# Four graph layers on eight cores: head products scaled per group and added on GpSimd, the last graph's third-layer products with stationary weights, another order

## Chip, cores and metric

One Trainium2 chip. The kernel runs on 8 cores, each with 4 of the 32 graphs and without exchange. The time is in device microseconds (us) of the slowest core.

## What is computed

Four graph layers follow one another, each with a residual and a layer norm. A graph has 256 nodes of 128 features and an adjacency matrix `adj`. Cut to what matters:

```python
# layer 0: 8 heads of width 128
fp     = (x @ fc_w + fc_b)                       # values of 8 heads
attn_h = softmax(leaky_relu(q_h + k_h.T + (1 - adj) * -1e9, 0.01))
x = norm(x + sigmoid(concat_h(attn_h @ fp_h) @ fp_w + fp_b + x))
# layer 1
h = relu(((1 + eps) * x + adj @ x) @ W1 + b1);   x = norm(x + h @ W2 + b2)
# layer 2
h = silu(rmsnorm((eps * x + adj @ x) @ W1 + b1) * w);  x = norm(x + h @ W2 + b2)
# layer 3: 4 heads of width 32
h = x @ W;  attn_h = softmax(where(adj > 0, leaky_relu(e_i + e_j, 0.2), -9e15))
x = norm(x + concat_h(attn_h @ h_h))
```

## The kernel before

All programs are written out by hand: for each engine, `ORDER` lists the steps as `graph:step/part`, and the engine works through its list in order. A step waits for the semaphores of those that feed it; steps on different engines overlap as far as the lists and the waits allow. There are four graphs (0 to 3), and most buffers come in two, for even and odd graphs. The eight PSUM banks are dealt out to TensorE's steps in turn: the step eight places later in TensorE's list takes the same bank, and `claim` waits until the earlier step's product has been read.

In layer 0 the products with `fp_w` are folded into the values, so a head's product has the width of the output (128 columns), with one more column for the sum of the weights: `attend` (L523) writes `GV = 129` columns for each head. The heads come in the groups 0 to 2, 3 to 5 and 6 to 7, and each group in two blocks of nodes, so a graph has six `attend` units; unit 0 and 1 are group 0, and so on. The path of a graph through layer 0:

- `rows0` (TensorE, L484), `kmax0`, `offsets0`, `logits0` (VectorE, L896 to L920), `exponentials0` (ScalarE), `split0` (two subtractions, VectorE L929 and L932 or GpSimd L1175 and L1178);
- for each pair of heads `spread0` (TensorE, L493), `edges0` (ScalarE, L726, four activations 128x256 into `Wt`) and `weights0` (VectorE, L974, four in-place operations with `limit`);
- `attend` on TensorE, then `head_sum` on VectorE for a group: two reciprocals of the weight sums (L987), and for each head and block one operation (L996) that multiplies the product in PSUM by the reciprocal and adds it to `zsum`, so 16 for a graph, each waiting for the one before it on the same block;
- `tanh0` (ScalarE, L744), `residual0` (GpSimd L1143 or VectorE L948), `moments/T` (VectorE), `rsqrt/T` (GpSimd, four small operations up to L1166), `norm/T` (ScalarE, L738).

Then layer 1 begins with `aggregate1` (TensorE, L535), which also needs `own_terms` of GpSimd (L1120). Layers 1 and 2 run through `sum1`, `hidden1`, `relu1`, `project1`, `residual1`, `moments/C`, `rsqrt/C`, `norm/C`, `aggregate2`, `sum2`, `hidden2`, `squares`, `gate` (L1043), `rms`, `tanh2`, `silu`, `turn_silu`, `project2`, `residual2`, `moments/D`, `rsqrt/D`, `norm/D`.

Layer 3 has `weights3` (VectorE, L974 again), then `attend3` (TensorE, L607), where the values are stationary and the product comes out with features in partitions; `out3_T` (ScalarE, L664) copies it, `turn_out3` (TensorE, L618) transposes it, and `normalise3` (VectorE, L1072 and L1074) divides by the sums. `residual3`, `moments/F`, `rsqrt/F`, `norm/F` and the store end a graph. `DIRECT` is empty. `FILLERS` puts products of zeros (L473) in front of some of TensorE's steps.

## Time and profile before

| | us |
|---|---|
| median of 3 runs | 138.95 |
| lowest and highest run | 137.79, 150.65 |
| the profiled execution | 138.74 |
| its span (slowest core, core 2) | 137.0 |
| spans of the eight cores | 134.1 to 137.0 |

The span goes from a core's first instruction to its last; 1.74 us of the profiled execution lie outside it. PE is TensorE, PEld its weight loads, DVE VectorE, ACT ScalarE, POOL GpSimd. A group's busy time is that of the union of its instructions, so it can be less than count times mean, as neighbours on an engine overlap a little. Each row on idle time names who ended it, as the profile infers it from semaphores.

### The profile page before, as it was taken

Reading aid. Unit: us, or ns where it says so; the run is one execution under the profiler, and the core shown is the slowest. Engines: PE = TensorE matmul, PEld = TensorE weight load, DVE = VectorE, ACT = ScalarE, POOL = GpSimd, SP = SyncE. Lnnn points to the kernel's source line nnn. Section 1 sums busy time; section 2 is a strip of 40 time slices with the busy share of each in tenths; the row PEclk is TensorE's granted clock in tenths of the full one; section 3 lists DMA queues with packets and bytes.
Section 4 is the critical chain, followed back from the end, with each engine's and each line's share of the span. In section 5 each row is a group of like instructions: output and inputs, shape, how many; then the busy total and the mean of one; then the engine's idle time right before and its main releaser. Section 6 shows DMA issues by size and latency. Waiting matters only on the chain.

```text
span 137.0 us, 2675 instructions; the slowest of 8 cores (134.1 to 137.0 us)
## 1 busy us (share of the span) xinstructions
PE 118.4 (86%) x761; PEld 89.6 (65%) x766; DVE 120.5 (88%) x411; ACT 93.0 (68%) x227; POOL 55.5 (41%) x94
## 2 busy tenths in 40 slices
...
GB/s 128 197 317 264 291 187 23 0 2 0 0 0 5 0 0 2 0 5 2 0 0 5 0 0 2 2 0 5 0 0 0 0 5 0 0 2 38 0 38 77
DMA packets 4573, 5.47 MB, mean 40 GB/s; under 512 B 336, under 2 KB 3920, under 8 KB 4560
## 3 DMA queue, kind: packets, MB, share of 16 engines
...
q8 instruction: 6, 0.10, 0.3%
...
## 4 chain that ended last, share of the span: by engine, by line
PE 44%; DVE 38%; issue 7%; POOL 4%; ACT 3%; POOLq 1%; another core or an unknown queue 0%; DVEq 0%
DVE Wt L974 15%; PE bank L523 14%; PE bank L510 10%; DVE zsum L996 4%; DVE x L1026 4%; PE bank L493 3%; PE bank L535 3%; PE bank L634 3%; PE bank L484 2%; DVE gate L1043 2%; DVE tanh L1050 2%; PE bank L553 1%; PE bank L437 1%; PE bank L562 1%; DVE kmax L896 1%
## 5 line engine op out<-in xcount | busy, mean ns | idle before, releaser
L726 ACT ACTIVATE Wt<-bank,minus_E,E 128x256 f32<-128x256 f32 x96 | 46.4, 584 | 4.7 <-PE bank L493 4.5
L974 DVE SCALAR_TENSOR_TENSOR Wt<-Wt,E,limit 128x256 f32<-128x256 f32 x96 | 45.0, 534 | 0.1
L523 PE MATMUL bank<-G,Wt 128*128 128x129 f32 x256 | 33.1, 286 | 1.3 <-ACT Wt L726 1.2
L523 PEld LDWEIGHTS bank<-G,Wt 128*128 128x128 f32 x256 | 31.7, 200 | 2.8 <-ACT Wt L726 1.3
L510 PE MATMUL bank<-Wp,xT 128*128 128x512 f32 x32 | 16.0, 618 | 0.3 <-ACT Wp L643 0.3
L996 DVE SCALAR_TENSOR_TENSOR zsum<-bank,rden,zsum 128x128 f32<-128x128 f32 x56 | 15.5, 343 | 0.3
L493 PE MATMUL bank<-row_R,select 72*128 72x256 bf16 x48 | 9.1, 294 | 2.9 <-DVE logs L920 2.9
L1143 POOL TENSOR_TENSOR x_twice<-zsum,x_twice 128x256 f32<-128x256 f32 x3 | 2.4, 804 | 19.2 <-ACT zsum L744 19.2
L664 ACT COPY G<-bank 128x512 f32<-128x512 f32 x16 | 9.3, 619 | 0.7 <-PE bank L510 0.6
L607 PE MATMUL bank<-Wt,V 128*64 128x256 f32 x64 | 9.3, 389 | 0.2
L510 PEld LDWEIGHTS bank<-Wp,xT 128*128 128x128 f32 x32 | 5.9, 203 | 4.7 <-issue 3.6
L763 ACT ACTIVATE tanh<-bank 128x512 f32<-128x512 f32 x8 | 4.8, 597 | 5.9 <-PE bank L563 4.9
L579 PEld LDWEIGHTS bank<-late_sb,silT 128*128 128x128 f32 x64 | 7.6, 191 | 1.8 <-ACT silT L664 1.0
L579 PE MATMUL bank<-late_sb,silT 128*128 128x128 f32 x64 | 7.9, 275 | 0.8 <-ACT silT L664 0.8
L493 PEld LDWEIGHTS bank<-row_R,select 72*128 72x128 bf16 x48 | 4.7, 102 | 5.9 <-DVE logs L920 3.1
L562 PE MATMUL bank<-late_sb,agg2T 128*128 128x512 f32 x16 | 8.4, 604 | 0.1
L1109 POOL TENSOR_SCALAR limit<-adjT 128x512 bf16<-128x512 f32 x3 | 1.9, 638 | 15.9 <-DMA adjT<-adjT 15.9
L769 ACT ACTIVATE tanh<-gate,half_rms 128x512 f32<-128x512 f32 x8 | 5.6, 722 | 3.5 <-POOL half_rms L1209 3.5
L1120 POOL TENSOR_TENSOR own<-adjT,own_share 128x256 f32<-128x256 f32 x8 | 6.4, 822 | 2.4 <-PE bank L535 2.4
L607 PEld LDWEIGHTS bank<-Wt,V 128*64 128x64 f32 x64 | 4.8, 136 | 3.4 <-DVE Wt L974 1.5
L535 PE MATMUL bank<-own,x 128*128 128x128 f32 x32 | 6.2, 279 | 0.0
L1043 DVE TENSOR_TENSOR gate<-bank,rows_sb 128x512 f32<-128x512 f32 x8 | 5.4, 678 | 0.3 <-ACT tanh L763 0.3
...
## 6 DMA issues: line engine op xcount, KB each, us to landing
...
```

The source lines that it names most:

```text
L493: mm = pe.matmul(out_bank[:, k * N:(k + 1) * N], select[:, h:h + 1].broadcast_to([QROWS, P]), upper_half(row_R[s][g % 2][:, :]), start=Tru ...
L510: pe.matmul(out_bank[:, :], xT[g][:, m * P:(m + 1) * P], Wp[:, 512 * half:512 * half + 512], start=True, stop=True).then_inc(sig.val_done, 1)
L523: mm = pe.matmul(out_bank[:, k:k + GV], Wt[p][:, m, h, n * P:(n + 1) * P], G[p][:, m, h, :], start=m == 0, stop=m == NB - 1)
L535: mm = pe.matmul(out_bank[:, n * P:(n + 1) * P], src[g % 2][:, m, :], block_mn, start=m == 0, stop=m == NB - 1)
L562: pe.matmul(out_bank[:, :], agg2T[g % 2][:, b * P:(b + 1) * P], W21, start=True, stop=False)
L579: mm = pe.matmul(out_bank[:, b * P:(b + 1) * P], silT[g % 2][:, b, j, :], W22[:, j, :], start=j == 0, stop=j == HID2 // P - 1)
L607: mm = pe.matmul(out_bank[k * HALF:(k + 1) * HALF, c * N:(c + 1) * N], V3[g % 2][:, m, h, :], Wt3[g % 2][:, m, h, :], start=m == 0, stop=m ...
L664: nc.scalar.copy(dst, src).then_inc(ready, 1)
L726: nc.scalar.activation(weight_buffer[s][p][:, m, h, :], bank(g, f"spread{s}", c)[:, k * N:(k + 1) * N], ACT.Relu, scale=E[s][p][:, m, h:h ...
L974: nc.vector.scalar_tensor_tensor(out=w, in0=w, scalar=E2[s][p][:, m, h:h + 1], in1=limit[g][:, m, :], op0=ALU.add, op1=ALU.min).then_inc(s ...
L996: nc.vector.scalar_tensor_tensor(out=zsum[p][:, n, :], in0=products[n][:, h - lo, 0:P], scalar=rden[p][:, n, h:h + 1], in1=(x_bias if h == ...
L1043: nc.vector.tensor_tensor(gate[g % 2][:, b, :], bank(g, "hidden2", b)[:, :], RMSW, ALU.mult).then_inc(sig.gate_done[b], 1)
```

## The change

`DIRECT` becomes `(3,)`, `head_sum` is taken apart, and all four orders are other ones.

- VectorE keeps the reciprocals, as `rden`. The scaling is a step `head_scale` for a group: on VectorE two operations (one for each block) of 128x384 that read the PSUM bank and the reciprocals, and write the scaled products into `Wt`, whose weights have been used by then; on ScalarE one activation 128x128 for each head and block. VectorE scales groups 0 and 1 of graphs 0 to 2 and group 0 of graph 3, ScalarE the other five (22 activations). A bank of `attend` is free when `head_scale` has read it.
- GpSimd adds the heads: `add_early` (one addition of 128x768 and three of 128x256) after groups 0 and 1, `add_late` (two of 128x256) after group 2; each waits for the one before it. `tanh0` waits for `add_late`, and graphs 2 and 3's `edges0`, which overwrite `Wt`, for the additions of graphs 0 and 1.
- For graph 3 `attend3` takes the weights as stationary operand, 16 products of 33 columns that come out with nodes in partitions; its `out3_T` and `turn_out3` are gone, and `normalise3` reads the product.
- Moved between engines: graph 0's `split0`, `limits` of graph 1, `bias2` of graphs 1 and 2 and `residual3` of graph 1 from VectorE to GpSimd; graph 3's `split0`, graph 2's `residual0` and `bias1` from GpSimd to VectorE. `bias_terms` comes in four parts that follow one another. Six filler products in layer 3 take the place of eight.

The diff, cut; of the orders only the new lists around what the text speaks of:

```diff
 ...
 NBLOCKS = 2
-DIRECT = ()
+DIRECT = (3,)
 GROUPS = ((0, 3), (3, 6), (6, 8))
+HEAD_SUMS = 6
 ...
     scalar="""
 ...
+        0:offsets0 0:value_weights/1 0:value_weights/0 0:exponentials0 0:values/2 0:factors0 0:values/1 1:exponentials0
+        0:values/0 0:edges0/0 0:edges0/1 0:values/3 1:values/2 0:bias_high 0:edges0/2 1:values/1 0:bias_middle
+        1:values/0 0:edges0/3 1:factors0 2:exponentials0 1:values/3 1:edges0/1 3:exponentials0 1:edges0/0 1:edges0/2
+        1:edges0/3 2:values/1 0:head_scale/2 2:values/3 2:values/0 2:factors0 2:values/2 0:tanh0 2:edges0/0 2:edges0/1
+        0:norm/T 2:edges0/3 2:edges0/2 3:values/3 0:sum1 3:values/1 1:head_scale/2 0:relu1 3:values/0 3:values/2
+        1:tanh0 3:factors0 3:edges0/1 3:edges0/0 1:norm/T 3:edges0/3 1:sum1 3:edges0/2 1:relu1 0:sum2 2:head_scale/2
+        0:squares/0 2:tanh0 0:squares/1 3:head_scale/1 2:norm/T 0:tanh2/0 2:sum1 1:sum2 3:head_scale/2 2:relu1
+        0:tanh2/1 3:tanh0 1:squares/0 1:squares/1 0:silu_T/1 0:silu_T/0 3:norm/T 3:sum1 2:sum2 1:tanh2/1 3:relu1
+        1:tanh2/0 0:x3_T 1:silu_T/0 2:squares/0 1:silu_T/1 2:squares/1 2:tanh2/0 3:sum2 2:tanh2/1 0:factors3
+        0:exponentials3 3:squares/1 0:values3 3:squares/0 1:x3_T 2:silu_T/1 2:silu_T/0 3:tanh2/1 3:tanh2/0 0:edges3/1
+        3:silu_T/0 3:silu_T/1 1:factors3 1:values3 1:exponentials3 0:edges3/0 2:x3_T 1:edges3/1 0:out3_T
 ...
     vector="""
 ...
+        0:qk_weights 0:kmax0 0:bias_terms/0 0:bias_terms/1 0:bias_terms/2 0:bias_terms/3 0:logits0 1:kmax0 1:offsets0
+        1:logits0 2:kmax0 0:weights0/0 2:offsets0 2:logits0 0:qk3_weights 0:weights0/1 3:kmax0 0:bias0 3:offsets0
+        0:weights0/2 1:split0 3:logits0 0:rden/0 0:weights0/3 0:head_scale/0 0:rden/1 0:head_scale/1 1:weights0/1
+        0:rden/2 1:weights0/0 3:split0 1:weights0/3 1:weights0/2 1:rden/0 0:moments/T 1:head_scale/0 2:weights0/0
+        1:rden/1 1:head_scale/1 2:weights0/1 1:rden/2 2:weights0/2 2:weights0/3 1:residual0 0:residual1 1:moments/T
+        2:rden/0 0:moments/C 2:head_scale/0 3:weights0/1 2:rden/1 0:norm/C 2:head_scale/1 3:weights0/0 2:rden/2
+        3:weights0/2 1:residual1 3:weights0/3 1:moments/C 2:residual0 3:rden/0 2:moments/T 1:norm/C 3:rden/1
+        3:head_scale/0 0:gate/1 0:gate/0 0:silu/0 2:bias1 3:rden/2 0:silu/1 3:moments/T 2:residual1 0:bias2 2:moments/C
+        1:gate/0 0:residual2 2:norm/C 1:gate/1 0:moments/D 1:silu/1 0:norm/D 1:silu/0 3:residual1 3:moments/C 0:kmax3
 ...
+        3:offsets3 0:moments/F 3:logits3 1:weights3/0 2:weights3/1 2:weights3/0 1:normalise3 3:weights3/0 0:norm/F
+        1:moments/F 2:normalise3 3:weights3/1 2:residual3 1:norm/F 2:moments/F 3:normalise3 3:residual3 3:moments/F
+        2:norm/F 3:norm/F""",
     gpsimd="""
 ...
+        0:split0 0:limits 0:own_terms 0:bias_rest 0:x_terms 1:limits 2:split0 0:add_early 2:limits 0:add_late
+        0:residual0 1:own_terms 0:rsqrt/T 1:x_terms 0:bias1 1:add_early 3:limits 1:add_late 0:rsqrt/C 1:rsqrt/T
+        2:x_terms 3:x_terms 2:add_early 1:bias1 2:add_late 2:own_terms 1:rsqrt/C 0:rms 2:rsqrt/T 3:add_early 3:add_late
+        3:residual0 3:own_terms 3:rsqrt/T 2:rsqrt/C 1:rms 3:bias1 1:bias2 0:rsqrt/D 2:bias2 3:rsqrt/C 2:rms 3:bias2
+        1:rsqrt/D 3:rms 2:rsqrt/D 1:split3 3:rsqrt/D 2:split3 0:residual3 3:split3 0:rsqrt/F 1:residual3 1:rsqrt/F
 ...
-    0:fold_qk=3 0:rows0=2 2:spread3/1=8"""
+    0:fold_qk=3 0:rows0=2 2:rows3=2 3:turn_K3=4"""
 ...
         if name == "attend":
-            return [(self.head_added, heads_added(g, UNITS[args[0]][0]))]
+            group = UNITS[args[0]][0]
+            engine = next(e for e in ("vector", "scalar") if (g, "head_scale", (group,)) in program(e))
+            return [(self.heads_scaled[engine], count(engine, "head_scale", g, group))]
 ...
+        def scaled(g, heads):
+
+            return Wt[g % 2][:, :, heads, 0:P]
 ...
                     pe.wait_ge(sig.V3_ready, g + 1)
+                    if g in DIRECT:
+                        for h in range(H3):
+                            pe.wait_ge(sig.weight_ready[3], part_count("vector", "weights", 3, g, h))
+                            for n in range(NB):
+                                k = (n * H3 + h) * GV3
+                                for m in range(NB):
+                                    mm = pe.matmul(out_bank[:, k:k + GV3], Wt3[g % 2][:, m, h, n * P:(n + 1) * P],
+                                                   V3[g % 2][:, m, h, 0:GV3], start=m == 0, stop=m == NB - 1)
+                        mm.then_inc(sig.direct_done, 1)
+                        return
 ...
+                def head_scale(g, group):
+
+                    p, (lo, hi) = g % 2, GROUPS[group]
+                    act.wait_ge(sig.rden_ready, count("vector", "rden", g, group))
+                    for n in range(NB):
+                        for h in range(lo, hi):
+                            k = (h - lo) * GV
+                            last = nc.scalar.activation(scaled(g, h)[:, n, :], bank(g, "attend", UNITS.index((group, n)))[:, k:k + P],
+                                                        ACT.Copy, scale=rden[p][:, n, h:h + 1])
+                    last.then_inc(sig.heads_scaled["scalar"], 1)
 ...
-                def head_sum(g, group):
+                def rdens(g, group):
 
                     p, (lo, hi) = g % 2, GROUPS[group]
                     units = [UNITS.index((group, n)) for n in range(NB)]
-                    products = [bank(g, "attend", u)[:, 0:(hi - lo) * GV].rearrange("p (h e) -> p h e", e=GV) for u in units]
                     dve.wait_ge(sig.attn_done, max(count("tensor", "attend", g, u) for u in units))
-                    if lo == 0 and g >= 2:
-                        dve.wait_ge(sig.y["T"], g - 1)
+                    if g >= 2:
+                        for engine in ("vector", "scalar"):
+                            if (g - 2, "head_scale", (group,)) in program(engine):
+                                dve.wait_ge(sig.heads_scaled[engine], count(engine, "head_scale", g - 2, group))
+                    for n, u in enumerate(units):
+                        sums = bank(g, "attend", u)[:, 0:(hi - lo) * GV].rearrange("p (h e) -> p h e", e=GV)[:, :, P]
+                        last = nc.vector.reciprocal(rden[p][:, n, lo:hi], sums)
+                    last.then_inc(sig.rden_ready, 1)
+
+                def head_scale(g, group):
+
+                    p, (lo, hi) = g % 2, GROUPS[group]
+                    dve.wait_ge(sig.rden_ready, count("vector", "rden", g, group))
                     for n in range(NB):
-                        last = nc.vector.reciprocal(rden[p][:, n, lo:hi], products[n][:, :, P])
-                    last.then_inc(sig.rden_ready, 1)
-                    dve.wait_ge(sig.rden_ready, count("vector", "head_sum", g, group))
-                    if lo == 0:
-                        dve.wait_ge(sig.x_bias_ready, g + 1)
-                    for h in range(lo, hi):
-                        for n in range(NB):
-                            if h > 0:
-                                dve.wait_ge(sig.head_added, sum_before(g, h, n))
-                            nc.vector.scalar_tensor_tensor(
-                                out=zsum[p][:, n, :], in0=products[n][:, h - lo, 0:P], scalar=rden[p][:, n, h:h + 1],
-                                in1=(x_bias if h == 0 else zsum)[p][:, n, :], op0=ALU.mult,
-                                op1=ALU.add).then_inc(sig.head_added, 1)
-
-                def sum_before(g, h, n):
-
-                    group = next(k for k, (lo, hi) in enumerate(GROUPS) if lo <= h - 1 < hi)
-                    return heads_added(g, group) - NB * (GROUPS[group][1] - h) - (NB - 1 - n)
+                        products = bank(g, "attend", UNITS.index((group, n)))[:, 0:(hi - lo) * GV]
+                        last = nc.vector.tensor_tensor(scaled(g, slice(lo, hi))[:, n], products.rearrange("p (h e) -> p h e", e=GV)[:, :, 0:P],
+                                                       rden[p][:, n, lo:hi].unsqueeze(2).broadcast_to([P, hi - lo, P]), ALU.mult)
+                    last.then_inc(sig.heads_scaled["vector"], 1)
 ...
-                    products = bank(g, "turn_out3")[:, :].rearrange("p (k e) -> p k e", e=HALF)
+                    if g in DIRECT:
+                        products = bank(g, "attend3")[:, 0:NB * H3 * GV3].rearrange("p (k e) -> p k e", e=GV3)
+                    else:
+                        products = bank(g, "turn_out3")[:, :].rearrange("p (k e) -> p k e", e=HALF)
                     den = rden3[p][:, :, :].rearrange("p b h -> p (b h)")
-                    dve.wait_ge(sig.out3_done, g + 1)
+                    if g in DIRECT:
+                        dve.wait_ge(sig.direct_done, 1)
+                    else:
 ...
+
+                    nc.gpsimd.tensor_tensor(dst, a, b, ALU.add).then_inc(sig.heads_added, 1)
+                    pool.wait_ge(sig.heads_added, HEAD_SUMS * g + k)
+
+                def add_early(g):
+
+                    wait_scaled(g, 0, 1)
+                    z = scaled(g, slice(0, 3))
+                    add_heads(g, 1, z, z, scaled(g, slice(3, 6)))
+                    pool.wait_ge(sig.x_bias_ready, g + 1)
+                    add_heads(g, 2, z[:, :, 1], z[:, :, 1], x_bias[g % 2][:, :, :])
+                    add_heads(g, 3, z[:, :, 0], z[:, :, 0], z[:, :, 2])
+                    add_heads(g, 4, z[:, :, 0], z[:, :, 0], z[:, :, 1])
+
+                def add_late(g):
+
+                    wait_scaled(g, 2)
+                    z = scaled(g, slice(0, H0))
+                    add_heads(g, 5, z[:, :, 6], z[:, :, 6], z[:, :, 7])
+                    if g >= 2:
+                        pool.wait_ge(sig.y["T"], g - 1)
+                    add_heads(g, 6, zsum[g % 2][:, :, :], z[:, :, 6], z[:, :, 0])
 
                 def residual0(g):
 ...
```

## Rows read from the trace of the kernel before

**Rows 1.** page, busy us, share of the span and instructions of each engine

```profile
PE 118.4 (86%) x761; PEld 89.6 (65%) x766; DVE 120.5 (88%) x411; ACT 93.0 (68%) x227; POOL 55.5 (41%) x94
```

**Rows 2.** spans and mean granted TensorE clocks of cores

```profile
core 2: 137.0 us, clock 0.963
core 3: 136.4 us, clock 0.950
...
core 7: 135.9 us, clock 0.961
```

**Rows 3.** busy us by stretch, core 2: length, engines (instructions), clock, DMA, GB/s

```profile
20.00:33.00 13.00, 8.76 (x61) 7.06 (x60) 12.45 (x32) 9.97 (x24) 8.19 (x10) 0.94 0.04 12
...
60.00:80.00 20.00, 19.95 (x159) 18.42 (x159) 19.68 (x75) 11.45 (x28) 10.93 (x19) 1.00 0.01 2
...
97.00:131.00 34.00, 27.92 (x186) 18.35 (x188) 32.45 (x100) 26.30 (x69) 13.58 (x20) 1.00 0.02 5
```

**Rows 4.** busy us by stretch, core 0

```profile
20.00:33.00 13.00, 10.28 (x72) 8.11 (x71) 12.72 (x37) 12.10 (x28) 6.32 (x8) 1.00 0.03 8
```

**Rows 5.** timeline of PE, core 2: start, length, line, idle before and releaser

```profile
22.90 4.87 PE L523 MATMUL bank<-G,Wt 128*128 128x129 f32 x36 [1.25 <-ACT Wt L726]
...
32.25 1.03 PE L493 MATMUL bank<-row_R,select 72*128 72x256 bf16 x4 [2.91 <-DVE logs L920]
```

**Rows 6.** timeline of PE, core 2, at 85 us

```profile
85.41 0.46 PE L535 MATMUL bank<-own,x 128*128 128x128 f32 x2
```

**Rows 7.** timeline of PE, core 4, at 32 and at 83 us

```profile
32.38 0.63 PE L493 MATMUL bank<-row_R,select 72*128 72x256 bf16 x4 [1.46 <-POOL row_R L1178]
...
82.98 0.46 PE L535 MATMUL bank<-own,x 128*128 128x128 f32 x2
```

**Rows 8.** timeline of DVE, core 2, around 30 us

```profile
29.88 0.25 DVE L987 RECIPROCAL rden<-bank 128x3 f32<-128x3 f32 x2
...
31.72 0.47 DVE L920 TENSOR_SCALAR logs<-bank,offset 104x256 f32<-104x256 f32 x1
```

**Rows 9.** costliest groups by line: shapes and count, busy us, mean ns, idle before

```profile
L974 DVE SCALAR_TENSOR_TENSOR Wt<-Wt,E,limit 128x256 f32<-128x256 f32 x96 | 45.0, 534 | 0.1
...
L996 DVE SCALAR_TENSOR_TENSOR zsum<-bank,rden,zsum 128x128 f32<-128x128 f32 x56 | 15.5, 343 | 0.3
...
L1043 DVE TENSOR_TENSOR gate<-bank,rows_sb 128x512 f32<-128x512 f32 x8 | 5.4, 678 | 0.3 <-ACT tanh L763 0.3
...
L738 ACT ACTIVATE x<-x_twice,shift,rstd_T 128x128 f32<-128x128 f32 x8 | 3.5, 498 | 0.6 <-POOL shift L1166 0.6
...
L1196 POOL TENSOR_TENSOR x1b<-x,rows_sb 128x256 f32<-128x256 f32 x4 | 2.9, 730 | 1.5 <-ACT x L738 1.5
...
L1074 DVE TENSOR_TENSOR out<-bank,rden 128x256 f32<-128x256 f32 x4 | 1.7, 424 | 0.1
...
L1182 POOL TENSOR_TENSOR Wt<-rows_sb,bias_rows 128x512 f32<-128x512 f32 x1 | 1.2, 1152 | 0.0
```

**Rows 10.** instructions of L974: shortest, median and longest in ns

```profile
L974 DVE SCALAR_TENSOR_TENSOR Wt<-Wt,E,limit x96: 465/477/1379, 18.6 to 127.7; 128x256 f32<-128x256 f32 x96
```

**Rows 11.** timeline of POOL, core 2, around 80 us

```profile
79.08 1.65 POOL L1120 TENSOR_TENSOR own<-adjT,own_share 128x256 f32<-128x256 f32 x2 [2.36 <-PE bank L535]
81.30 0.73 POOL L1143 TENSOR_TENSOR x_twice<-zsum,x_twice 128x256 f32<-128x256 f32 x1 [0.56 <-ACT zsum L744]
```

**Rows 12.** chain that ended last, in order of time: start, length

```profile
79.64 1.14 DVE zsum L996 x4
...
82.06 0.49 DVE stats_T L1011 x2
82.55 0.23 DVE mv_T L1014 x2
```

**Rows 13.** timeline of PE, core 3, last stretch

```profile
124.98 0.63 PE L618 MATMUL bank<-ident,out3T 128*128 128x128 f32 x4 [1.80 <-ACT out3T L664]
```

**Rows 14.** timeline of DVE, core 3, last stretch

```profile
130.46 0.21 DVE L1072 RECIPROCAL rden<-bank 128x8 f32<-128x8 f32 x1 [1.30 <-PE bank L618]
```

More of the change, by code:

```diff
@@ L99 @@
-    gpsimd="""
-        0:limits 2:limits 0:x_terms 1:x_terms 0:own_terms 0:bias_rest 2:split0 0:residual0 1:own_terms 0:rsqrt/T
-        3:split0 0:bias1 3:limits 1:rsqrt/T 2:x_terms 0:rsqrt/C 3:x_terms 1:bias1 2:residual0 2:own_terms 2:rsqrt/T
-        2:bias1 1:rsqrt/C 0:rms 3:own_terms 3:residual0 3:rsqrt/T 2:rsqrt/C 1:rms 3:bias1 0:rsqrt/D 3:rsqrt/C 2:rms
-        1:rsqrt/D 3:rms 3:bias2 2:rsqrt/D 1:split3 3:rsqrt/D 2:split3 0:residual3 3:split3 0:rsqrt/F 1:rsqrt/F
+        0:fold_qk 0:rows0 0:fold_values/1 0:fold_values/0 1:rows0 0:values/2 0:turn_K0 0:values/1 0:values/0
@@ new lines @@
+        2:attend/1 2:attend/2 3:spread0/0 3:spread0/3 2:attend/3 3:spread0/2 2:attend/4 2:attend/5 1:aggregate1
+        0:aggregate2 1:hidden1 3:attend/0 1:project1 0:hidden2/1 0:hidden2/0 3:attend/3 3:attend/1 3:attend/2
+        1:aggregate2 3:attend/4 3:attend/5 2:aggregate1 2:hidden1 0:turn_silu/0 1:hidden2/1 1:hidden2/0 0:turn_silu/1
+        2:project1 0:project2 3:aggregate1 2:aggregate2 3:hidden1 2:hidden2/0 3:project1 0:turn_x3 1:turn_silu/1
+        1:turn_silu/0 0:rows3 2:hidden2/1 1:project2 3:aggregate2 0:values3 0:turn_K3 3:hidden2/1 3:hidden2/0 1:turn_x3
@@ L195, in __init__ @@
         self.out3_done, self.sum3_done, self.out3_read = new("out3_done"), new("sum3_done"), new("out3_read")
+        self.direct_done = new("direct_done")
         self.out_stored = each("out_stored", 2)
@@ L229, in count @@
     return named.index((g, part)) + 1
-def heads_added(g, group):
-    done = 0
-    for graph, name, args in program("vector"):
-        if name == "head_sum":
-            done += NBLOCKS * (GROUPS[args[0]][1] - GROUPS[args[0]][0])
-            if (graph, args) == (g, (group,)):
-                return done
 def parts(g, s, c):
@@ L1086, in _ @@
                     weights0=lambda g, c: weights(g, 0, c), weights3=lambda g, c: weights(g, 3, c),
-                    head_sum=head_sum, moments=moments, norm=norm, residual1=residual1, gate=gates, silu=silu, residual2=residual2, normalise3=normalise3,
+                    rden=rdens, head_scale=head_scale, moments=moments, norm=norm, residual1=residual1, gate=gates, silu=silu, residual2=residual2, normalise3=normalise3,
                     qk_weights=qk_weights, qk3_weights=qk3_weights,
```

81 lines of the change are left out of this document (33 added, 48 removed).

## Prediction

> **What bounds the kernel now.** The page's first part comes first: VectorE is busy 120.5 us of the span and TensorE 118.4, ScalarE 93.0, GpSimd only 55.5 [rows 1]. An average hides stages, so the table by stretches is next. From 20 to 33 us TensorE works 8.76 of 13.00 us on the slowest core and VectorE 12.45: VectorE's list sets the pace [rows 3]. From 60 to 80 us TensorE works 19.95 of 20.00, and GpSimd 10.93 [rows 3]. From 97 to 131 us VectorE is the bound again, 32.45 of 34.00, with TensorE at 27.92 [rows 3]. So an operation taken off VectorE pays at the front and at the end; in the middle it is hidden under TensorE.
>
> The timelines then show three single places. At the front TensorE waits 1.25 us for graph 0's first weights and 2.91 us for VectorE's `3:logits0` [rows 5], which frees a bank and stands in VectorE's list behind `0:weights0/3` and `0:head_sum/0` [rows 8]. On core 4 that wait is 1.46 us and TensorE starts again at 32.38, on core 2 at 32.25; yet core 4 reaches `3:aggregate1` at 82.98 and core 2 at 85.41 [rows 5 to 7]. Core 2's mean clock over 20 to 33 us is 0.94, core 0's 1.00 [rows 3, 4]: after the longer wait the clock fell to its lower level, and that cost 85.41 - 82.98 + 0.13 = 2.6 us. Second, around 80 us graph 3's last head sum, `tanh0`, `residual0`, `moments/T` and `rsqrt/T` stand one behind the other on the chain that ended last [rows 12], and `3:aggregate1` follows. Third, on core 3 TensorE idles 1.80 us before graph 2's last transposes, and VectorE then waits 1.30 us for graph 3's [rows 13, 14].
>
> **Part by part.** *Scaling.* 64 operations leave VectorE: 56 take 15.5 us [rows 9], so all 64 take 17.7. In come 14 of 128x384 from PSUM. The trace has 128x256 at 0.42 and 128x512 at 0.68 [rows 9]; between them 0.55, so 7.7 us (bounds 5.9 and 9.5). The reciprocals stay. The moved steps take off five 128x256 or smaller operations and a `limits` more than they bring, under 1 us in all. VectorE loses about 10 us of 120.5. ScalarE gets 22 activations 128x128; the nearest, with two operands for each partition, take 3.5 / 8 = 0.44 us [rows 9], so 9.7 us at most on 93.0; I take 0.38 each.
>
> *Adding.* GpSimd adds 256 wide in 0.73 us and works 512 wide in 1.15 [rows 9], so 768 wide is about 1.57. A graph costs 1.57 + 5 x 0.73 = 5.2, four graphs 20.9 us on 55.5.
>
> What it does to VectorE is in the weights' row: 477 ns at the median, 534 at the mean, 1379 at the longest [rows 9, 10], while the head sums, with one operand in PSUM, take 343 [rows 9]. The excess is 96 x 0.057 = 5.5 us over a GpSimd load of 55.5, so 20.9 more would bring 2.1; if each addition held a VectorE operation for its whole length, 20.9. I take 4, in the middle, where TensorE hides it. The Trainium skill (SBUF — State Buffer, "SBUF: two separate sides") has VectorE operations with two SBUF inputs and GpSimd operations exclude each other for a whole instruction; by that the toll is the upper bound. The Trainium skill (GPSIMD Engine Reference, "Engine selection") also advises VectorE for elementwise work as GpSimd is about twice as slow; here 0.73 stands against 0.42 for 256 columns, and the sum by it is not another one.
>
> *Front.* `3:logits0` now stands ahead of `0:weights0/3`. What holds TensorE next is `1:spread0/3`, whose bank is that of `0:attend/0`, freed by `0:head_scale/0` behind the weights. Those ended at 29.88 [rows 8]; with two scalings of 0.55 that is 31.0 instead of 32.25, so -1.25. Newly ahead of it are `1:split0`, `3:logits0` and `0:rden/0` (some 1.6 us); no longer ahead are `0:split0`, `1:limits` and, for the first weights, `2:offsets0` and `2:logits0`, about as much. Those last two also let the first weights begin sooner, which I let take 1.15 of the 1.25 us before 22.90. Together -2.4. Bounds: nothing, as ScalarE is busy 12.10 of 13.00 on core 0 and paces the weights [rows 4], and all idle time, 13.00 - 10.28 = 2.7 there [rows 4] and 4.2 on core 2 [rows 3]. With the wait gone, core 2's clock should hold: another -2.6 there.
>
> *Graph 3's way into layer 1.* Its last group took 1.14 us on VectorE [rows 12]; four activations take 1.5: +0.4. `add_late` is a new wait on GpSimd, +1.46. `3:own_terms`, 1.65 us, ran before `residual0` [rows 11] and now stands behind it and ahead of `rsqrt/T`; `moments/T`, 0.72 [rows 12], runs in its shadow: +0.9. Behind it queue `2:rsqrt/C` and `1:rms`, so graph 2's `aggregate2` and graph 1's `tanh2` wait as well. VectorE reaches the last reciprocals sooner by the two shorter groups, but ScalarE scales only behind `2:sum1` and `1:sum2`; -0.5. Sum +2.3 before `3:aggregate1`. Bounds: 0, if TensorE has other work, and +4.5, if `add_early` (1.57 + 3 x 0.73 = 3.8 us) isn't through when `add_late` could start.
>
> *End.* In the VectorE stretch `2:bias2` and `1:residual3` are gone, 2 x 0.42 = 0.85 us (bounds 0 and 2). `out3_T` and `turn_out3` of graph 3 go: worth 1.30 us on core 3 [rows 14]; on core 2 other work of VectorE covers them: nothing. Fewer fillers cost nothing, as TensorE has room there [rows 3].
>
> **The sum** is made on spans, against the profiled execution: 138.74 us, 1.74 of them outside the span; it is 0.2 below the median of 138.95. Core 2: 137.0 - 2.6 - 2.4 + 2.3 - 0.85 = 133.45. Core 3: 136.4 - 2.4 + 2.3 - 0.85 - 1.3 = 134.15. Core 7: 135.9 - 2.4 + 2.3 - 0.85 = 134.95 [rows 2]. The last is the slowest; with 1.74 the time is 136.7 us, 1.6% less.
>
> **Rivals.** *Forecast, 0.40:* 136.7, own range 135.2 to 138.2. About a third of that lies below 136.2.
>
> *The longer way of graph 3 is hidden, 0.28.* TensorE has work of other graphs until then, and the front gives all 2.7 us: 135.9 - 2.7 - 0.85 + 1.74 = 134.1. For it speaks that the new list puts `0:project2` and `2:project1` ahead of `3:aggregate1`; against it, that the old one does so too.
>
> *The front gains little, 0.20.* ScalarE, full at the front [rows 4], keeps the weights where they are: -0.5 instead of -2.4 gives 138.6.
>
> *Slower: GpSimd's queue becomes the bound, 0.12.* From 60 to 80 us it has 20.00 - 10.93 = 9.1 us free [rows 3]; graphs 2 and 3 bring 2 x 5.2 = 10.4, in order, with each graph's `rsqrt` behind the additions. Short by 1.3, and if some 30 operations of that stretch, with VectorE's in the way, take 0.82 us each, as the two of `own_terms` do [rows 11], and not 0.73 [rows 9], by some 4; TensorE then waits longer than the 2.91 us after which core 2's clock fell. 136.7 + 4 + 2.6 = 143.3. It decides from 5 us above the forecast. By the exclusion that the Trainium skill states (SBUF — State Buffer, "SBUF: two separate sides") this is the way that the time would go if VectorE won most of the collisions.
>
> **From chances to range.** Faster by over 2% is below 136.2 us, slower above 141.7; 2% is about what a measurement of this kernel tells from no change. Faster: 0.14 of the forecast and 0.28, 0.42. Slower: 0.10 of the last. Same: 0.26 + 0.20 + 0.02 = 0.48. The range goes from 132.5, the hidden way with core 2's larger idle time, to 140.5, which leaves most of the slower case out.
>
> **What would show it.** Front: no wait of TensorE above 1.5 us before graph 0's last `attend`, and a granted clock of 1.00 there on core 2. Scaling: VectorE's operations near 0.55 us, its busy time near 114. Adding: GpSimd near 76 us, 1.57 and 0.73 for the two widths, more weights above 0.9 us. Graph 3: an idle gap of TensorE of about 2 us before `3:aggregate1`, ended by `norm/T`. End: no wait of VectorE for TensorE before graph 3's `normalise3`. The forecast is wrong if GpSimd shows no idle time from 50 us on, if ScalarE's scaling takes well over 0.44 us, or if a new wait drops the clock.

## The result and the profile after

| | before | after |
|---|---|---|
| median, us | 139.12 (137.79 to 150.65) | 149.99 (149.55 to 152.26) |
| ratio | 1 | 1.080, 95% interval 1.070 to 1.091 |
| spans of the eight cores, us | 134.1 to 137.0 | 145.3 to 147.4 |

The change made the kernel 8% slower, where 136.7 us was forecast. The run of 150.65 us fell in a slower state, and the ratios here and below compare fast runs alone. The page of the changed kernel, its busy times and the groups that the change speaks of (`weights0` and `weights3`, called the weights here, were L974 and are L1000; `head_scale` is L764 on ScalarE and L1024 on VectorE):

```profile
PE 124.0 (84%) x771; PEld 93.1 (63%) x776; DVE 120.4 (82%) x359; ACT 98.4 (67%) x248; POOL 83.8 (57%) x120
...
L1000 DVE SCALAR_TENSOR_TENSOR Wt<-Wt,E,limit 128x256 f32<-128x256 f32 x96 | 54.9, 634 | 0.1
...
L764 ACT ACTIVATE Wt<-bank,rden 128x128 f32<-128x128 f32 x22 | 6.3, 386 | 4.5 <-DVE rden L1015 4.5
...
L1024 DVE TENSOR_TENSOR Wt<-bank,rden 128x384 f32<-128x384 f32 x14 | 7.0, 543 | 0.1
```

VectorE has 52 instructions fewer and is no less busy: 120.4 us on core 4, the slowest now, against 120.5 on core 2, the slowest before [rows 1]. The scalings cost what was foreseen, 0.543 us on VectorE and 0.386 on ScalarE. What ate the gain stands in the second line: the 96 weights took 54.9 us, mean 634 ns, where they had taken 45.0 and 534 on core 2 [rows 9]. Core 2 was the odd one: on each of the other seven cores of the kernel before they took 42.5 us, as on core 4, where VectorE was busy 118.0 us:

```profile
L974 DVE SCALAR_TENSOR_TENSOR Wt<-Wt,E,limit 128x256 f32<-128x256 f32 x96 | 42.5, 508 | 0.1
```

Core for core the weights rose by 12.4 us on seven cores and by 9.9 on core 2. Their spread (shortest, median and longest in ns) tells that most are as short as ever, and some are four times as long [rows 10]:

```profile
L1000 DVE SCALAR_TENSOR_TENSOR Wt<-Wt,E,limit x96: 465/478/2032, 18.0 to 139.6; 128x256 f32<-128x256 f32 x96
```

GpSimd's operations are long as well. Its groups by shape, core 4 (L1174 are the additions, L1234 the first subtraction of `split0` and `split3`):

```profile
L1174 POOL TENSOR_TENSOR Wt<-Wt 128x256 f32<-128x256 f32 x12 | 12.6, 1049 | 2.4 <-ACT Wt L764 1.7
L1174 POOL TENSOR_TENSOR Wt<-Wt 128x768 f32<-128x768 f32 x4 | 7.8, 1948 | 2.7 <-DVE Wt L1024 2.5 <-ACT Wt L764 0.2
L1234 POOL TENSOR_TENSOR row_R<-row_R 36x256 f32<-36x256 f32 x3 | 6.2, 2071 | 5.8 <-ACT row_R L712 5.8
```

Two timelines of core 4, GpSimd's and then VectorE's (start, length, line), show both halves of it:

```profile
40.46 3.93 POOL L1174 TENSOR_TENSOR Wt<-Wt 128x256 f32<-128x256 f32 x1 [1.67 <-ACT Wt L764]
...
51.52 2.00 POOL L1174 TENSOR_TENSOR Wt<-Wt 128x768 f32<-128x768 f32 x1
53.60 0.79 POOL L1174 TENSOR_TENSOR Wt<-Wt,x_bias 128x256 f32<-128x256 f32 x1
54.47 1.65 POOL L1174 TENSOR_TENSOR Wt<-Wt 128x256 f32<-128x256 f32 x2
...
126.75 4.05 POOL L1234 TENSOR_TENSOR row_R<-row_R 36x256 f32<-36x256 f32 x1 [2.41 <-ACT row_R L712]
```

```profile
40.56 3.24 DVE L1000 SCALAR_TENSOR_TENSOR Wt<-Wt,E,limit 128x256 f32<-128x256 f32 x8
...
50.86 4.67 DVE L1000 SCALAR_TENSOR_TENSOR Wt<-Wt,E,limit 128x256 f32<-128x256 f32 x4
...
125.51 4.83 DVE L1000 SCALAR_TENSOR_TENSOR Wt<-Wt,E,limit 128x256 f32<-128x256 f32 x12
```

At 50.86 four weights take 4.67 us beside graph 1's additions, where four took 1.67 undisturbed. At 40.46 and at 126.75 it is the other way: the weights run at 0.4 us each, and one GpSimd operation of some 0.7 us takes about 4.

TensorE pays. Its busy time in stretches of core 6 (length, then PE, PEld, DVE, ACT, POOL with their instructions, clock, DMA, GB/s), before and then after:

```profile
30.00:40.00 10.00, 8.55 (x60) 6.83 (x59) 9.89 (x35) 8.99 (x21) 2.15 (x3) 1.00 0.01 2
40.00:60.00 20.00, 19.91 (x144) 16.51 (x143) 19.28 (x72) 18.35 (x46) 11.16 (x21) 1.00 0.00 2
60.00:75.00 15.00, 15.00 (x119) 13.60 (x118) 14.77 (x53) 8.01 (x21) 7.82 (x14) 1.00 0.00 1
75.00:95.00 20.00, 19.79 (x133) 16.05 (x133) 17.02 (x61) 13.31 (x33) 10.21 (x19) 1.00 0.01 2
```

```profile
30.00:40.00 10.00, 8.44 (x37) 5.94 (x38) 9.93 (x20) 8.66 (x21) 5.52 (x7) 0.83 0.00 1
40.00:60.00 20.00, 17.78 (x128) 14.76 (x127) 17.38 (x39) 16.04 (x43) 16.69 (x19) 1.00 0.00 1
60.00:75.00 15.00, 13.35 (x96) 11.26 (x96) 15.00 (x37) 10.13 (x27) 11.88 (x17) 1.00 0.01 2
75.00:95.00 20.00, 16.48 (x121) 14.13 (x121) 14.50 (x47) 11.01 (x32) 16.93 (x29) 1.00 0.01 1
```

From 40 to 75 us TensorE was idle 0.1 of 35 us, now 3.9; from 75 to 95 it was 0.2, now 3.5. From 30 to 40 us the clock also fell, to 0.83: a third of that stretch at the lower level, 1.2 GHz. The three longest waits of TensorE between 40 and 82 us, core 4:

```profile
48.21 1.98 PE L514 MATMUL bank<-Wp,xT 128*128 128x512 f32 x4 [1.84 <-DVE Wt L1024]
...
67.06 0.46 PE L539 MATMUL bank<-own,x 128*128 128x128 f32 x2 [1.42 <-ACT x L753]
...
80.27 0.46 PE L539 MATMUL bank<-own,x 128*128 128x128 f32 x2 [1.28 <-DVE x L1048]
```

The kernel before has none above 0.2 us on that core from 33 to 86 us. The first is for the bank that `1:head_scale/0` frees. That step stands in VectorE's list behind `0:moments/T`, where VectorE itself had waited for GpSimd's `0:residual0`:

```profile
46.54 0.49 DVE L1033 BATCH_NORM_STATS2 stats_T<-x_twice 128x6 f32<-128x128 f32 x2 [2.58 <-POOL x_twice L1202]
```

`0:residual0` was late because the addition at 40.46, ahead of it in the same chain, took 3.93 us; at 0.73 it would have come 3.2 us sooner, more than VectorE's whole wait (an estimate from these rows). So here it was the hold-up of GpSimd that came back to VectorE and then to TensorE. The other two waits are for graph 1's `norm/T` and `norm/C`.

Starts of some steps on core 4, read from the timelines, tell where the 10 us come in. `one_addition` is an experiment below: the changed kernel without five of a graph's six additions.

| step | before | after | one_addition |
|---|---|---|---|
| `0:sum1`, behind graph 0's `aggregate1` | 48.9 | 54.7 | 51.4 |
| `1:sum1` | 61.5 | 68.6 | 63.3 |
| `3:sum1` | 84.2 | 94.8 | 87.5 |
| `3:norm/D` | 110.1 | 119.8 | 113.7 |
| `3:weights3/1` | 124.1 | 138.4 | 131.1 |
| `3:norm/F` | 131.6 | 144.5 | 137.2 |

### The profile page after: what moved, and what is told of

Same layout as the page of the kernel before. It is cut to its first block, busy times and chain, and to the rows that moved or that the text cites. A ratio compares the mean times of both kernels' runs of the same rounds, so it can differ in the third digit from the quotient of the medians.

```text
span 147.4 us, 2704 instructions; the slowest of 8 cores (145.3 to 147.4 us)
## 1 busy us (share of the span) xinstructions
PE 124.0 (84%) x771; PEld 93.1 (63%) x776; DVE 120.4 (82%) x359; ACT 98.4 (67%) x248; POOL 83.8 (57%) x120
## 4 chain that ended last, share of the span: by engine, by line
DVE 22%; POOL 15%; PE 14%; ACT 8%; issue 7%; POOLq 1%; another core or an unknown queue 0%; DVEq 0%; ACTq 0%
DVE Wt L1000 10%; POOL row_R L1234 4%; POOL Wt L1174 3%; ACT Wt L741 3%; PE bank L527 3%; PE bank L621 2%; DVE x L1048 2%; PE bank L539 2%; POOL own L1148 2%; PE bank L557 1%; PE bank L583 1%; DVE Wt L1024 1%; POOL rstd_T L1220 1%; PE bank L497 1%; ACT Wt L764 1%
## 5 line engine op out<-in xcount | busy, mean ns | idle before, releaser
L1000 DVE SCALAR_TENSOR_TENSOR Wt<-Wt,E,limit 128x256 f32<-128x256 f32 x96 | 54.9, 634 | 0.1
L1174 POOL TENSOR_TENSOR Wt<-Wt 128x256 f32<-128x256 f32 (+1 forms) x16 | 20.4, 1274 | 5.1 <-DVE Wt L1024 2.5
L1234 POOL TENSOR_TENSOR row_R<-row_R 36x256 f32<-36x256 f32 (+1 forms) x5 | 7.6, 1518 | 18.7 <-ACT row_R L712 18.7
L1072 DVE SCALAR_TENSOR_TENSOR tanh<-tanh,gate 128x512 f32<-128x512 f32 x8 | 5.9, 744 | 4.9 <-ACT tanh L795 4.8
L764 ACT ACTIVATE Wt<-bank,rden 128x128 f32<-128x128 f32 x22 | 6.3, 386 | 4.5 <-DVE rden L1015 4.5
L621 PE MATMUL bank<-Wt,V 128*64 128x256 f32 x48 | 8.2, 456 | 0.1
L1024 DVE TENSOR_TENSOR Wt<-bank,rden 128x384 f32<-128x384 f32 x14 | 7.0, 543 | 0.1
L539 PEld LDWEIGHTS bank<-own,x 128*128 128x128 f32 x32 | 4.7, 191 | 3.8 <-issue 2.2
L922 DVE TENSOR_REDUCE kmax<-bank 8x1 f32<-8x256 f32 (+1 forms) x8 | 3.4, 430 | 4.0 <-PE bank L488 3.8
L753 ACT ACTIVATE x<-x_twice,shift,rstd_T 128x128 f32<-128x128 f32 x8 | 3.5, 485 | 4.6 <-POOL shift L1225 4.6
```

Of the source, the lines that this page charges most:

```text
L539: mm = pe.matmul(out_bank[:, n * P:(n + 1) * P], src[g % 2][:, m, :], block_mn, start=m == 0, stop=m == NB - 1)
L621: mm = pe.matmul(out_bank[k * HALF:(k + 1) * HALF, c * N:(c + 1) * N], V3[g % 2][:, m, h, :], Wt3[g % 2][:, m, h, :], start=m == 0, stop=m ...
L1000: nc.vector.scalar_tensor_tensor(out=w, in0=w, scalar=E2[s][p][:, m, h:h + 1], in1=limit[g][:, m, :], op0=ALU.add, op1=ALU.min).then_inc(s ...
L1024: last = nc.vector.tensor_tensor(scaled(g, slice(lo, hi))[:, n], products.rearrange("p (h e) -> p h e", e=GV)[:, :, 0:P], rden[p][:, n, lo ...
L1174: nc.gpsimd.tensor_tensor(dst, a, b, ALU.add).then_inc(sig.heads_added, 1)
L1234: nc.gpsimd.tensor_tensor(two_parts, two_parts, upper_half(two_parts), ALU.subtract).then_inc(sig.rest_done[s], 1)
```

## The experiments

Two theories at first. *Hold-up*: VectorE's weights and GpSimd's additions, which both read two operands from SBUF, keep each other waiting. *Longer way or queue*: each graph's sum now goes through three engines and GpSimd's list. A third, *order*: the new lists are worse by themselves. Ratios are to the kernel before on the same chip, with 95% intervals.

**adds_on_vector.** `add_early` and `add_late` moved as they are:

```diff
-  gpsimd: ... 0:add_early 2:limits 0:add_late ...
+  vector: ... 0:rden/2 0:add_early 1:weights0/0 0:add_late ...   (and so for graphs 1 to 3)
-  nc.gpsimd.tensor_tensor(dst, a, b, ALU.add)
+  nc.vector.tensor_tensor(dst, a, b, ALU.add)
```

> The changed kernel, but with the six additions of each graph on VectorE instead of GpSimd, each placed where its operands are ready; scaling as changed. Theory hold-up: VectorE does some 2.4 us a graph more itself (estimate: 768 wide at 0.9, five of 256 at 0.3), but its weights come back from 634 to some 530 ns, so its busy time stays near 120 us and the kernel runs in 137 to 143 us. Theory longer way: each graph's sum still goes VectorE, ScalarE, VectorE, ScalarE, and VectorE now waits in its own queue for the scaled group; then 145 to 150 us although the weights are short again.

Measured: 150.17 us, ratio 1.084 (1.078 to 1.089). Its groups on VectorE, core 4:

```profile
L1000 DVE SCALAR_TENSOR_TENSOR Wt<-Wt,E,limit 128x256 f32<-128x256 f32 x96 | 43.3, 515 | 0.2
...
L1037 DVE TENSOR_TENSOR Wt<-Wt 128x256 f32<-128x256 f32 x12 | 5.1, 423 | 1.5 <-ACT Wt L764 1.2
L1037 DVE TENSOR_TENSOR Wt<-Wt 128x768 f32<-128x768 f32 x4 | 4.2, 1039 | 0.0
```

The weights came back by 11.6 us, as hold-up said, but VectorE spends 13.1 on the 24 additions, 9.3 of them on the 16 of these two rows, and the time didn't move. So GpSimd's additions had cost VectorE about as much as making them itself. The 137 to 143 us were wrong, and 150 is what the longer way had said: with short weights and VectorE at 120.7 us on core 4, against 118.0 in the kernel before, something besides hold-up costs too.

**adds_as_memset** and **one_addition** take the reading of SBUF away, and then the operation too:

```diff
-  nc.gpsimd.tensor_tensor(dst, a, b, ALU.add)
+  nc.gpsimd.memset(unread[:, 0:1792 if k == 1 else 768], 0.0)    # additions 1 to 5 (one_addition: nothing)
```

> The changed kernel with five of the six additions of each graph left out and a GpSimd memset on an unread tile in the place of each, sized to take about as long (1792 columns for the 768 wide addition, 768 for the others), with the same waits and signals; the output lacks the sum over heads. GpSimd is as occupied and the way from scaling to tanh as long, but GpSimd reads nothing from SBUF in that time. Theory hold-up by reads: weights back to 520 to 560 ns and 138 to 143 us. Theory longer way or GpSimd's queue: the time stays at 147 to 151 us. If weights stay above 600 ns with memsets of the expected length, GpSimd's writes hold VectorE up too.

> The changed kernel with five of the six additions of each graph left out and nothing in their place (the output lacks six heads and the residual bias): scaling, order and direct products as changed, GpSimd's queue 17 us shorter than with the memsets, and each graph's sum some 4 us sooner. Theory that the way through GpSimd (its queue and the five handed-over results) costs the 5 us which the memset run kept: 137 to 140 us. Theory order: 142 to 145 us, as with the memsets.

Measured: 143.81 us, ratio 1.038 (1.031 to 1.046), and 144.42 us, 1.042 (1.038 to 1.047). Both kernels leave out most of the sum over heads. With memsets of 0.74 and 1.59 us the weights stand at 528 ns on core 4 (44.6 us):

```profile
L1001 DVE SCALAR_TENSOR_TENSOR Wt<-Wt,E,limit 128x256 f32<-128x256 f32 x96 | 44.6, 528 | 0.3 <-ACT Wt L742 0.3
```

So hold-up is worth 1.080 - 1.038, some 6 us. With the memsets, on core 4, VectorE waits for `residual0` 0.8 us at the longest, TensorE's wait of 1.84 us is gone, and those of 1.42 and 1.28 are 0.43 and 0.33. That GpSimd's queue were the rest is refuted: 17.7 us less in it (60.7 us busy on core 4 against 78.4) changed nothing. VectorE is down at 110 us in both, and 5.5 us of loss stay. Where, the stretches of `one_addition` on core 6 tell:

```profile
30.00:40.00 10.00, 7.53 (x43) 4.91 (x42) 9.93 (x26) 8.77 (x22) 1.77 (x3) 1.00 0.00 1
40.00:60.00 20.00, 19.86 (x151) 17.15 (x150) 16.50 (x51) 18.66 (x50) 10.53 (x18) 1.00 0.01 2
60.00:75.00 15.00, 14.65 (x109) 12.72 (x107) 12.91 (x40) 9.76 (x28) 9.51 (x18) 1.00 0.00 1
75.00:95.00 20.00, 17.52 (x113) 13.90 (x113) 12.59 (x39) 12.84 (x35) 10.19 (x20) 1.00 0.00 1
```

From 40 to 75 us TensorE is full again and VectorE has 5.6 us to spare: there its relief buys nothing. TensorE loses 1.0 us before 40 and 2.3 after 75, there most of all in waits for `0:silu_T` and `2:norm/C` (1.08 and 0.88 us on core 4).

**unread_adds, unread_scales, unread_memsets**: the kernel before, its order and its results, with six GpSimd operations a graph on a tile that nothing reads.

```diff
+  gpsimd: ... g:unread_adds ...      (ahead of g:residual0; graph 1: behind 0:bias1)
+  pool.wait_ge(sig.head_added, heads_added(g, 0))
+  6x nc.gpsimd.tensor_tensor(unread[:, 0:w], unread[:, 0:w], unread[:, 768:768 + w], ALU.add)   # w = 768, then 256
   scales:  nc.gpsimd.tensor_scalar on 1408 and 552 columns;  memsets: nc.gpsimd.memset of 1792 and 768
```

> The kernel before with six GpSimd additions per graph added on a tile that nothing reads (one of 768 columns, five of 256), started when the first group of heads is summed; nothing waits for their result but GpSimd's own queue. Theory hold-up: weights rise from 534 to 600 to 650 ns and VectorE's busy time by 6 to 11 us; before had VectorE as its fullest engine (88%), so the time rises to 143 to 149 us. Theory that the hold-up is hidden under TensorE (as the prediction had it): weights rise, but the time stays at 137.5 to 141 us.

> The kernel before with six GpSimd memsets per graph on an unread tile, at the places of the unread additions of the run before and sized alike (1792 columns took 1.59 us, 768 took 0.74; the additions without collision some 1.57 and 0.73). That run took 153.0 us with weights at 588 to 609 ns, and VectorE waited 6.6 us for graph 3's residual, which stood behind the additions in GpSimd's queue. Theory hold-up by operands read from SBUF: weights back to 525 to 540 ns, VectorE's busy time back to 120 us, and what remains is the queue: 142 to 147 us. Theory that only GpSimd's queue costs: 151 to 154 us.

> As the memsets, but each a GpSimd multiply-and-add by constants on an unread tile, which reads one operand from SBUF (552 and 1408 columns, to take some 0.73 and 1.6 us). Theory that any GpSimd operation that reads SBUF collides with the weights: as the unread additions, weights near 590 ns and 150 to 153 us. Theory that two SBUF operands on both sides are what collides: as the memsets.

Measured, for additions, memsets and scales: 153.00 us, ratio 1.106 (1.100 to 1.112); 146.27, 1.060 (1.054 to 1.066); 150.02, 1.085 (1.080 to 1.090). The additions took longer than either theory had said, as GpSimd's queue came on top. VectorE's weights and GpSimd's operations on core 4, first with additions, then scales, then memsets:

```profile
L976 DVE SCALAR_TENSOR_TENSOR Wt<-Wt,E,limit 128x256 f32<-128x256 f32 x96 | 50.4, 590 | 0.1
...
L1143 POOL TENSOR_TENSOR unread<-unread 128x256 f32<-128x256 f32 x20 | 15.7, 785 | 1.6
L1143 POOL TENSOR_TENSOR unread<-unread 128x768 f32<-128x768 f32 x4 | 7.2, 1812 | 0.0
```

```profile
L976 DVE SCALAR_TENSOR_TENSOR Wt<-Wt,E,limit 128x256 f32<-128x256 f32 x96 | 48.5, 570 | 0.1
...
L1143 POOL TENSOR_SCALAR unread<-unread 128x552 f32<-128x552 f32 x20 | 13.9, 693 | 1.7
L1143 POOL TENSOR_SCALAR unread<-unread 128x1408 f32<-128x1408 f32 x4 | 5.4, 1360 | 0.0
```

```profile
L976 DVE SCALAR_TENSOR_TENSOR Wt<-Wt,E,limit 128x256 f32<-128x256 f32 x96 | 42.8, 512 | 0.1
...
L1142 POOL MEMSET unread<- 128x768 f32 x20 | 14.8, 739 | 1.2
L1142 POOL MEMSET unread<- 128x1792 f32 x4 | 6.3, 1586 | 0.0
```

Same place, 22.9, 19.3 and 21.1 us on GpSimd, and nobody needs the values: weights at 590, 570 and 512 ns, where the kernel before has 508 on this core. Operations that read SBUF hold VectorE up: 7.9 us in all with two operands and 6.0 with one, which for each us on GpSimd is nearly as much. Memsets don't. The theory that it takes two SBUF operands on both sides falls for GpSimd's side. The price of the additions' reading is 1.106 - 1.060, some 6 us again. The memsets' own 6% is a queue: graph 3's `residual0` stands behind them, and VectorE's waits, core 4, have

```profile
DVE stats_T L1013 <- POOL x_twice L1151: 6.3, 1, 6.3
```

against 1.3 us before. In a list that wasn't made for it GpSimd's queue does cost, then; in the changed kernel's list it didn't.

The Trainium skill (SBUF — State Buffer, "SBUF: two separate sides") has it that a VectorE operation with two SBUF inputs and a GpSimd operation exclude each other, but only if the latter reads SBUF. The three runs agree, with 512 ns for the memsets against 570 and 590. The Trainium skill (Perfetto Trace Analysis, "Optimizing Scalar/DVE Operations") also warns that moving operations between VectorE and GpSimd "might not help"; VectorE's 118.0 us before and 120.4 after on core 4 are that case.

**order_alone2** and **sums_alone**: the new order with the old sums, and the old order with the new sums.

```diff
   order_alone2 = after:  - g:rden/k g:head_scale/k   + g:head_sum/k     - add_early, add_late, ScalarE's head_scale
   sums_alone = before:   - g:head_sum/k   + g:rden/k g:head_scale/k (or ScalarE's)   + add_early, add_late
```

> The changed kernel's order, fillers and direct products of graph 3, with the old sums on VectorE (reciprocals, then product times reciprocal plus sum from PSUM), each group's sum where the changed kernel scales it, or where it takes the reciprocals if ScalarE scaled it. With the additions on VectorE and the weights short again the changed kernel still took 150 us, and without five additions 143.8 us at 10 us less work for VectorE, so the hold-up is not all. Theory order: the changed order is worth the other 5 to 6 us by itself; then 143 us or more here. Theory longer way (scaling and adding as steps of their own, passed between three engines): 136 to 140 us here.

> The kernel before with the changed head sums alone: VectorE takes reciprocals and scales the same 14 groups, ScalarE the other 22 heads, GpSimd adds; everything else in the order of before, with before's fillers and no direct products (four of the new ScalarE steps and the additions are put where the changed kernel has them). Theory order: the scheme itself is near neutral, and this stays within 136 to 142 us (its weights' hold-up hidden or not). Theory longer way plus hold-up: 146 us or more, weights above 600 ns.

`sums_alone`: 153.98 us, ratio 1.112 (1.108 to 1.117), weights 602 ns on core 4. The order theory had said 136 to 142 us here. So the new sums in the old order are slow by themselves, by more than the whole change; the new order isn't needed for the loss, and the change with it is 3% better. `order_alone2` took 160.99 us: on six cores of the profiled run the granted clock was 0.81 to 0.82, but cores 0 and 1, at 0.94, needed 151.4 and 149.2 us too, against 134.1 and 134.9 before. In part that is because the new list of GpSimd has `x_terms` too late for the old sums, by VectorE's waits on core 0:

```profile
DVE zsum L1014 <- POOL x_bias L1157: 6.7, 2, 3.6
```

The rest has no explanation here. Each half of the change was made for the other, so neither run gives the order's share of the loss, and it stays open.

**direct_alone**: the kernel before with `DIRECT = (3,)` and without `3:out3_T` and `3:turn_out3`.

```diff
-  DIRECT = ()
+  DIRECT = (3,)
-  tensor: ... 2:turn_out3 3:attend3 3:turn_out3        scalar: ... 2:out3_T 3:out3_T
+  tensor: ... 2:turn_out3 3:attend3                    scalar: ... 2:out3_T
```

> The kernel before with one part of the change: graph 3's third-layer products made directly with stationary weights, without its copy on ScalarE and its turning on TensorE; all else in the order of before. All theories: a gain at the end only, of 0 to 1.5 us (0.85 in the prediction), so 137.5 to 139.5 us, same. If it is slower by over 1 us, the eight short products of each head cost more on TensorE than the steps that they replace.

Measured: 139.41 us, ratio 1.006 (1.002 to 1.009): a small loss. Core 4, TensorE and then VectorE:

```profile
125.44 5.79 PE L611 MATMUL bank<-V,Wt 128*128 128x33 f32 x32
```

```profile
131.27 0.21 DVE L1091 RECIPROCAL rden<-bank 128x8 f32<-128x8 f32 x1 [2.10 <-PE bank L611]
```

The clock granted over 125 to 131 us was 0.63, and the short products (x32 in the profile) took 5.79 us; at full clock they took 1.87 + 1.97 in `two_moves`. In the kernel before the wide products (x16) and the transposes of core 4 took 1.95 + 0.63. On cores 1 and 6 of this run the short products took 3.80 and 3.82 us, VectorE had no such wait, and the spans were 134.7 and 134.9 us, against 136.8 to 137.2 on the other six: the loss goes with the lower clock, and without it the direct products show no gain either.

**two_moves** and **one_addition_moves** go after the rest.

```diff
-  gpsimd: ... 3:residual0 3:own_terms 3:rsqrt/T ... 2:split3 0:residual3 3:split3 ...
+  gpsimd: ... 3:residual0 3:rsqrt/T 3:own_terms ... 2:split3 0:residual3 ...
-  vector: ... 2:weights3/1 2:weights3/0 ...
+  vector: ... 2:weights3/1 3:split3 2:weights3/0 ...
   one_addition_moves: the same on one_addition, and vector: ... 0:gate/0 3:rden/2 0:silu/0 ...
```

> The changed kernel with two steps moved: graph 3's third-layer splitting goes from GpSimd, where its first operation took 4.1 us beside VectorE's weights of graph 2, to VectorE between two of these weight trains; and graph 3's own terms go behind its reciprocal root on GpSimd. Theory hold-up in both directions: the split takes under 1 us there and the end comes 2 to 3 us sooner, own terms another 0.9 us: 145.5 to 148 us. Theory order: the steps behind wait for TensorE and ScalarE anyway, and the time stays at 149 to 151 us.

> The run with one addition per graph (five left out, so the output lacks most heads; 144.4 us, 5.5 over the kernel before at 10 us less work for VectorE) with three steps moved: graph 3's third-layer splitting from GpSimd to VectorE between two weight trains, its own terms behind its reciprocal root on GpSimd, and its last reciprocals ahead of graph 0's first gating product on VectorE. Theory that the remainder lies in these places (the split held 3 us too long beside VectorE's weights, own terms 0.9 and the reciprocals 1 us on graph 3's way into layer 1): 139.5 to 142 us. Theory that it lies in TensorE's order and its clock: 143.5 to 145 us.

Measured: 149.15 us, ratio 1.080 (1.073 to 1.086), and 142.36 us, 1.029 (1.025 to 1.034). The split did what hold-up said: on VectorE it took 0.41 + 0.41 us, and TensorE's wait for it on core 4, after and then `two_moves`, went from 2.25 to 0.30:

```profile
131.63 0.39 PE L497 MATMUL bank<-row_R,select 72*128 72x256 bf16 x2 [2.25 <-POOL row_R L1237]
```

```profile
127.96 0.39 PE L497 MATMUL bank<-row_R,select 72*128 72x256 bf16 x2 [0.30 <-DVE row_R L958]
...
132.50 1.87 PE L612 MATMUL bank<-V,Wt 128*128 128x33 f32 x16
134.68 1.97 PE L612 MATMUL bank<-V,Wt 128*128 128x33 f32 x16 [0.30 <-DVE Wt L1000]
```

In the whole time `two_moves` gives nothing that stands clear of the interval (1.080, like the changed kernel), where 145.5 to 148 us had been expected of hold-up; without the additions three moves give 2.1, of 5.5. The other 4 us stay open. On core 4 `one_addition_moves` is behind the kernel before by 2.6 us at `0:sum1`, 3.4 at `3:sum1`, 3.1 at `3:norm/D` and 4.4 at `3:norm/F`: most of it has come in by graph 0's `sum1`, and some comes in at the end, but no run separates the places.

**front_adds_moved** turns the finding round: the kernel before, with two GpSimd steps moved away from VectorE's weights.

```diff
-  gpsimd: 0:limits 2:limits 0:x_terms 1:x_terms 0:own_terms 0:bias_rest 2:split0 ...
+  gpsimd: 0:limits 0:own_terms 2:limits 0:x_terms 0:bias_rest 1:x_terms 2:split0 ...
```

> The kernel before with two GpSimd steps moved in its queue, nothing added or left out: graph 0's own terms to where they run before VectorE's first weights, and graph 1's residual terms to where VectorE sums heads from PSUM. In before graph 0's first four weights took 2.85 us beside these steps, others 1.66. Theory hold-up: they take 1.7 us here, VectorE's front is 1.2 us shorter, and the kernel takes 137.3 to 138.3 us, 0.4 to 1% less than before. Theory that TensorE or the loads bound the front: the four weights are shorter, the time stays within 0.3%.

Measured: 138.04 us, ratio 0.9965 (0.9937 to 0.9993). Graph 0's first four weights on core 4, before and here:

```profile
20.81 2.86 DVE L974 SCALAR_TENSOR_TENSOR Wt<-Wt,E,limit 128x256 f32<-128x256 f32 x4
```

```profile
21.22 1.67 DVE L974 SCALAR_TENSOR_TENSOR Wt<-Wt,E,limit 128x256 f32<-128x256 f32 x4
```

They are 1.2 us shorter; of that 0.35%, some 0.5 us, reached the time, less than the 0.4 to 1% of hold-up and more than the 0.3% of the other theory. It is a version faster than both kernels, by little.

## Why the prediction was wrong

- *Scaling* held: 0.543 and 0.386 us against 0.55 and 0.38. The moved steps take off one operation and a `limits` more than they bring, not five: 64 - 14 + 2 are the 52 instructions that VectorE lost.
- *Adding* failed, and with it the forecast. The step said of the toll on the weights "I take 4, in the middle, where TensorE hides it". It was 54.9 - 45.0 = 9.9 us on core 2 and 12.4 on the others, inside the bounds of 2.1 and 20.9, and it wasn't hidden. TensorE was full from 60 to 80 us before [rows 3], but with operands and banks that came in time from a VectorE that was full as well, 19.68 of 20.00. That is no cover: once VectorE and GpSimd kept each other waiting, TensorE waited for `1:head_scale/0`, for graph 1's `norm/T` and for its `norm/C`. Hold-up cost some 6 us by two pairs of runs. The lower bound, 2.1, scaled the old excess with GpSimd's busy time, as if the new work fell beside weights no oftener than the old; and that excess, 5.5 us, was core 2's, where the other cores had 96 x 0.031 = 3.0. What was to be seen at VectorE 114 us and GpSimd 76 was 120.4 and 83.8.
- The prices of the additions, 1.57 and 0.73, were those of undisturbed operations; the additions took 1.95 (768 wide) and 1.05 (256 wide; 0.86 and 0.76 for the two kinds outside that row). The prediction counted the collision on VectorE alone. GpSimd waits too: 3.93 us for graph 0's first late addition, 4.05 for `3:split3`; so the upper bound, in which VectorE loses each time, wasn't reached.
- *Front*, -2.4 us. Half right: TensorE did 11.16 us of work from 20 to 33 us on core 2 instead of 8.76 [rows 3], and the wait named, for the bank that `0:head_scale/0` frees, is there on core 2:

```profile
31.91 0.40 PE L497 MATMUL bank<-row_R,select 72*128 72x256 bf16 x2 [1.79 <-DVE Wt L1024]
```

It was forecast under 1.5 us. Behind it the clock fell on six of the eight cores, to 0.83 over 30 to 40 us, where before only core 2 had lost it (0.66 there, 1.00 on the others). Graph 0's last `attend` ends at 35.1 us on core 4, 34.8 before: the front's gain was given back, and of core 2's clock only a part came back.
- *Graph 3's way into layer 1*, +2.3 us: from its last `attend` to `3:aggregate1` it took 10.4 us on core 4 (83.29 to 93.67), 7.4 before (75.58 to 82.98): +3.0. The steps named are there, `own_terms` with 1.43 us among them; the gap of TensorE right before `3:aggregate1` was 0.59 us and not about 2.
- *End*, -0.85 us and the direct products: VectorE's wait before graph 3's `normalise3` went, as said. But from `3:norm/D` to `3:norm/F` it took 24.7 us on core 4 instead of 21.5. `3:split3` held TensorE for 2.25 us of it, a collision that wasn't foreseen. The direct products, which alone brought a loss of 0.6% at the lower clock, ran at the full one here, in 3.68 us on core 4.
- The slower rival had the sign and 143.3 us, and in the main the wrong cause: GpSimd's list being full. From 60 to 80 us GpSimd has 15.25 of 20.00 on core 2, and with operations as long that read nothing the ratio was 1.038, without the operations 1.042. Its words "with VectorE's in the way" were nearer: GpSimd's list cost time where VectorE held it up.
- Hold-up is about half of the loss. The other 5.5 us came in where the sum had -2.4, +2.3 and -0.85 us; of these terms only graph 3's way came near its size, and how the 5.5 divide between the order and the longer way stays open.
- The chance of 0.10 for slower was too small: the one measured cost that could turn the sign had bounds ten times apart; the toll was put near the lower one, and the sum gave it nothing.
